# First phase of a Mamba, attention and gate kernel: broadcast loads issued directly behind delta's transfer, batch 0's elementwise work on VectorE, statistics ahead of the constants

## What was changed

SyncE issues `bcb[0]` and `ddb` 0 to 3 of the next batch directly behind delta's transfer, ahead of the store and load of `x_front`; for batch 0 both `bcb` loads go even before delta's transfer. `ddb` 4 and 5 stay at the top of the next iteration. For batch 0 VectorE takes over five elementwise operations of GpSimd (scale and shift by ln1, the sum into `x_front`, the subtraction for delta and the product delta*xc). VectorE takes the statistics of the first tile before it prepares the constants, and ScalarE and GpSimd do their waits and work for the constants later. In iteration -1 ScalarE applies the norm of batch 1 behind delta's softplus of batch 0 and not ahead of it.

```diff
...
                 if s:
-                    bc_load(i, 1)
-                    for j in range(2, 6):
+                    if i > 0:
+                        bc_load(i, 1)
+                    for j in range(4, 6):
                         dd_load(i, j)
...
                     e.dma_start(xh_back, rows_of(xh_dram[i % 4])).then_inc(xh_back_in, 16)
+                if i == -1:
+                    bc_load(0, 0)
+                    bc_load(0, 1)
                 if mid:
...
                     e.dma_start(dd_dram[b % 2].rearrange("(f p) c t -> p f c t", p=P), dd_out).then_inc(dd_sent, 16)
+                    if b > 0:
+                        bc_load(b, 0)
+                    for j in range(4):
+                        dd_load(b, j)
                 if front:
...
                         more_weights()
-                if mid:
-                    bc_load(i + 1, 0)
-                    dd_load(i + 1, 0)
-                    dd_load(i + 1, 1)
                 if back:
...
         def dve_first(e, own):
-            e.wait_ge(w_small, 64)
-            c0 = VEC["bf"][0]
-            e.tensor_scalar(half_bias, vec[:, c0:c0 + 4], 0.5, None, ALU.mult).then_inc(set_bias, 1)
-            c1 = VEC["conv_w"][0]
-            own.up(e.tensor_scalar(conv_half, vec[:, c1:c1 + 10], 0.5, None, ALU.mult))
-            c2 = VEC["in_c"][0]
-            e.tensor_scalar(in_c2, vec[:, c2:c2 + NF], 2.0, None, ALU.mult).then_inc(set_bias, 1)
-            e.wait_ge(exp_A, 1)
-            e.tensor_scalar(A_neg, A_neg, -1.0, None, ALU.mult).then_inc(set_A, 1)
+            def constants():
+                e.wait_ge(w_small, 64)
+                c0 = VEC["bf"][0]
+                e.tensor_scalar(half_bias, vec[:, c0:c0 + 4], 0.5, None, ALU.mult).then_inc(set_bias, 1)
+                c1 = VEC["conv_w"][0]
+                own.up(e.tensor_scalar(conv_half, vec[:, c1:c1 + 10], 0.5, None, ALU.mult))
+                c2 = VEC["in_c"][0]
+                e.tensor_scalar(in_c2, vec[:, c2:c2 + NF], 2.0, None, ALU.mult).then_inc(set_bias, 1)
+                e.wait_ge(exp_A, 1)
+                e.tensor_scalar(A_neg, A_neg, -1.0, None, ALU.mult).then_inc(set_A, 1)
...
                 moments(x_front, f_stats, f_mv).then_inc(f_var, 1)
+
+            def first_front():
+
+                e.wait_ge(h_raw, 1)
+                own.up(e.tensor_tensor(tok(T0), tok(T0), over_tiles(row("ln1_g")), ALU.mult))
+                e.wait_ge(own.sem, own.n)
+                e.tensor_tensor(tok(T0), tok(T0), over_tiles(row("ln1_b")), ALU.add).then_inc(h_ok, 1)
+                e.wait_ge(h_ok, 1)
+                e.wait_ge(xn_ok, 1)
+                e.tensor_tensor(x_front, x_front, tok(T0), ALU.add).then_inc(xh_ok, 1)
...
                 e.tensor_tensor(ln, ln, feat(mid1), ALU.add).then_inc(part_ok, 1)
+                if b == 0:
+                    e.wait_ge(part_ok, 2)
+                    e.tensor_tensor(ln, ln, w_, ALU.subtract).then_inc(d_ok, 1)
+                    e.wait_ge(d_ok, 1)
+                    e.tensor_tensor(w_, ln, xc[0], ALU.mult).then_inc(du_ok, 1)
...
-            for i in range(-2, NB + 2):
+            front_moments(0)
+            constants()
+            first_front()
+            for i in range(-1, NB + 2):
                 s, mid, front, back, gate = (0 <= i + d < NB for d in (0, 1, 2, -1, -2))
...
             e.activation(A_neg, vec[:, c2:c2 + NJ * SG], ACT.Exp).then_inc(exp_A, 1)
-            e.wait_ge(set_A, 1)
-            e.wait_ge(set_bias, 2)
-            e.wait_ge(set_pool, 2)
...
                 s, mid, front, back, gate = (0 <= i + d < NB for d in (0, 1, 2, -1, -2))
+                if i == -1:
+                    e.wait_ge(set_A, 1)
+                    e.wait_ge(set_bias, 2)
+                    e.wait_ge(set_pool, 2)
                 if s:
...
                         back_relu(i - 1, 5)
-                    if u == 8 and front:
+                    if u == 8 and front and i != -1:
                         front_apply(i + 2)
...
                         mid_soft(i + 1)
+                    if u == 9 and i == -1:
+                        front_apply(1)
                     if u == 10 and front:
...
             e.memset(c_state, 0.0).then_inc(c_init, 1)
-            e.wait_ge(w_small, 64)
-            e.wait_ge(set_bias, 2)
             e.wait_ge(set_pool, 1)
-            for f in range(NF):
-                e.wait_ge(c_init, 1)
-                e.tensor_scalar(c_state[:, f, :], c_state[:, f, :], in_c2[:, f:f + 1], None, ALU.add).then_inc(c_init, 1)
+
+            def state_init():
+                e.wait_ge(set_bias, 2)
+                for f in range(NF):
+                    e.wait_ge(c_init, 1)
+                    e.tensor_scalar(c_state[:, f, :], c_state[:, f, :], in_c2[:, f:f + 1], None, ALU.add).then_inc(c_init, 1)
...
                         hC(i, u)
-                    if u == 10 and mid:
+                    if u == 10 and mid and i >= 0:
                         mid_du(i + 1)
-                    if u == 9 and front:
+                    if u == 9 and front and i > -2:
                         front_scale(i + 2)
...
                         front_rms(i + 2)
-                        front_sum(i + 2)
+                        if i > -2:
+                            front_sum(i + 2)
+                        else:
+                            state_init()
                     if u == 14 and back:
```

## What the kernel has to compute

```python
h = layernorm(x, ln1_g, ln1_b)                     # x is already layer-normed once
xz = rmsnorm(h, rms_w) @ in_proj_w
xi, z = jnp.split(xz, 2, axis=-1)
xc = silu(causal_conv(xi, conv_w) + conv_b)        # 4 taps
dbc = xc @ x_proj_w
delta = jax.nn.softplus(dbc[..., :dt_rank] @ dt_proj_w + dt_proj_b)
Bm, Cm = dbc[..., dt_rank:dt_rank + N], dbc[..., dt_rank + N:]    # N = 16 states
deltaA = jnp.exp(delta[..., None] * A)
BX = (delta * xc)[..., None] * Bm[:, :, None, :]
h = dA * h + bx                                    # over time, for each feature and state
y = (jnp.einsum('ben,bn->be', h, c) + D_param * xc) * silu(z)
```

## The kernel as it stood

| | |
|---|---|
| time, median of 3 runs | 1724.57 us |
| profiled execution | 1722.45 us, span 1720.6 us |
| busy, of the span | PE 81%, DVE 68%, ACT 51%, POOL 40% |
| POOL L868 hb<-ddb,bcb, 128x1024 f32, x128 | mean 2403 ns; idle before it 128.4 us, of it 82.5 for DMA ddb<-dd |
| DVE L503 scan, x224 | mean 1213 ns; idle before it 81.0 us, of it 73.4 for POOL hb L868 |
| DVE L506 hb<-psum,bcb, 128x1024 f32, x112 | mean 1225 ns |
| dd<-dd_out, x8, 1024 KB | 4.0 us from issue to landing |
| ddb<-dd, x64, 512 KB | 8.9 us from issue to landing |

### Its profile

How to read it: one execution, slowest core, us unless ns; L and a number is a source line. 1 busy time by engine, 2 the same in 40 slices (tenths; PEclk the granted TensorE clock), 3 DMA queues, 4 the chain that set the end, 5 groups by cost and what they waited for, 6 DMA issues and landing times. The chain is left out here.

```text
span 1720.6 us, 17276 instructions
## 1 busy us (share of the span) xinstructions
PE 1392.9 (81%) x5520; PEld 659.7 (38%) x5520; DVE 1165.9 (68%) x1819; ACT 885.4 (51%) x1512; POOL 696.3 (40%) x407
## 2 busy tenths in 40 slices
PE   2332677979798989899973889999999999999994
PEld 1100343545444454545531223434443434343432
DVE  1296978978887888883125787676767667666325
ACT  3545456657574847453210465556555554645533
POOL 3466777859595967671313221212112121200000
PEclk9666788989999999999985799999999999999997
DMA  4424124151515151601035332423332332320034
GB/s 150 156 72 161 61 91 155 54 179 39 207 40 196 37 195 35 190 25 37 13 90 130 75 84 67 99 63 92 69 82 69 88 74 63 75 62 2 27 115 153
DMA packets 93785, 158.03 MB, mean 92 GB/s; under 512 B 8592, under 2 KB 74704, under 8 KB 90576
## 3 DMA queue, kind: packets, MB, share of 16 engines
q1 hardware_dynamic: 93696, 156.94, 30.8%
HBM read 110.91 MB, written 46.01 MB: 91 GB/s over the span
## 5 line engine op out<-in xcount | busy, mean ns | idle before, releaser
L1232 DVE TENSOR_REDUCE mx<-psum 128x1 f32<-128x512 f32 x512 | 345.4, 687 | 210.3 <-PE psum L1717 208.1
L1483 ACT ACTIVATE pw<-psum 128x512 f32<-128x512 f32 x512 | 300.2, 597 | 317.1 <-PE psum L1732 316.1
L868 POOL TENSOR_TENSOR hb<-ddb,bcb 128x1024 f32<-128x1024 f32 x128 | 304.9, 2403 | 128.4 <-DMA ddb<-dd 82.5
L503 DVE TENSOR_TENSOR_SCAN psum<-psum,hb 128x512 f32<-128x512 f32 x224 | 261.6, 1213 | 81.0 <-POOL hb L868 73.4
L1717 PE MATMUL psum<-kp,qp 96*128 96x512 bf16 x512 | 204.8, 401 | 45.8 <-DVE mx L1232 24.9
L694 ACT ACTIVATE psum<-ddb,A_neg 128x512 f32<-128x512 f32 x256 | 165.5, 680 | 132.7 <-DVE hb L506 68.8
L1732 PE MATMUL psum<-qp,kp 99*128 99x512 bf16 x512 | 197.5, 387 | 7.3 <-ACT pw L1483 6.0
L1625 POOL TENSOR_TENSOR rstd<-rstd,neg_half 128x4 f32<-128x4 f32 x16 | 16.3, 1019 | 410.8 <-DVE rstd L1217 410.8
L1743 PE MATMUL psum<-pw,v_sb 128*32 128x512 f32 x1024 | 138.1, 611 | 3.6 <-DVE ot L1256 2.3
L506 DVE TENSOR_TENSOR hb<-psum,bcb 128x1024 f32<-128x1024 f32 x112 | 137.2, 1225 | 3.9
L928 PE MATMUL psum<-back,w 128*128 128x512 f32 x256 | 115.3, 605 | 8.3 <-ACT back L710 8.3
(11 more groups left out here) (184 smaller groups left out, 2165.4 us busy)
## 6 DMA issues: line engine op xcount, KB each, us to landing
ddb<-dd SPq DMA_DIRECT2D x64, 512.0 KB, 8.9
bcb<-bc SPq DMA_DIRECT2D x32, 512.0 KB, 7.8
parts<-parts_sb SPq DMA_DIRECT2D x96, 128.0 KB
dd<-dd_out SPq DMA_DIRECT2D x8, 1024.0 KB, 4.0
qp<-parts SPq DMA_DIRECT2D x32, 256.0 KB, 7.7
kp<-parts SPq DMA_DIRECT2D x16, 384.0 KB, 4.6
x_front<-x_dram SPq DMA_DIRECT2D x8, 512.0 KB, 3.9
xh<-x_front SPq DMA_DIRECT2D x8, 512.0 KB, 2.9
```

The source lines that it names most:

```text
L503: e.tensor_tensor_scan(to[:, g, :], a[:, g, :], h[:, g, :], 0.0, ALU.mult, ALU.add).then_inc(scan_ok, 1)
L868: e.tensor_tensor(hb[n % NHB], ddb[k % NSLOT][:, 1:2, :].to_broadcast([P, 2, L]), bcb[q][:, 0, :, :], ALU.mult).then_inc(bx_ok, 1)
L1232: used.up(e.tensor_reduce(mx[u % 2][:, n:n + 1], bank(used.n % 2), AXIS.X, ALU.max))
L1483: e.activation(pw[n % NPW], bank(5 + n % 2), ACT.Exp, scale=HD ** -0.5).then_inc(exp_ok, 1)
```

## On the chip

The kernel now needs 3.7% less time.

The changed kernel takes 1659.78 us (median of 4 runs, 1658.89 to 1660.36) where the kernel before takes 1724.38 us. The ratio is 0.9626, with a 95% interval of 0.9609 to 0.9642: 64.6 us or 3.7% less.

What follows compares the result with a forecast made beforehand. In the first phase VectorE was taken to set the pace, waiting mostly for operands of a batch's first scan; 19 us at the start plus 26 at the boundaries made 45 us saved, hence 1680 us, range 1662 to 1696.

Steps and rivals of the forecast that it cites:

- Idle time at the boundaries: VectorE's idle time before a batch's first scan, about 41 us over six later boundaries; 26 us of it counted as saved.
- The deduction for TensorE: At batch boundaries, TensorE's xi product for the next batch would stand before the output product: 2 us lost each time.
- The deduction for ScalarE: In batches with a gate, ScalarE's turned front and first decay would take 1 to 2 us more.
- The start: Batch 0's serial chain up to the first scan at 84.40 us: first scan at 65 to 66 us, about 19 us saved.
- The rival: GpSimd's products and VectorE's work slow each other, TensorE's chain lengthens, gains vanish: 1728 us; slower given 0.03.

## Looking back

### Why the forecast was right on the direction and too small

**What the outcome rests on.** The kernel got 64.6 us faster (1724.4 to 1659.8 us), and most of it comes from where SyncE issues the loads of the next batch's delta, B and C. With this new order alone the kernel took 1667.6 us against 1722.3 us; with all of the change but this order it took 1713.8 us. Before, these loads stood in the one queue behind the store of `x_front`, which went out 10.7 us after delta's transfer at each of six boundaries, and behind that store's landing. So they landed after VectorE had ended its batch, and it sat idle for 3.5 to 10.5 us at each of six boundaries. Now they are issued as soon as delta has landed, and the next batch's first scan follows directly on the last one's work. The kernel before bears this out by itself: at the seventh boundary, into the last batch, there is no `x_front` left to store, the first loads of delta went out 4.7 us after its transfer (686.79 to 691.53), and VectorE had no gap.

**Idle time at the boundaries: right.** I read 41 us off the trace as the sum of the six boundary gaps. The way from the first scan of the phase to the last shrank by 44.4 us (696.8 to 652.4), in the changed kernel and, to 0.3 us, in the kernel with only the loads reordered (652.1). VectorE's waits for GpSimd's product fell by 40.6 us (52.9 to 12.3, the start left out).

**The deduction for TensorE: wrong in sign.** I took off 2 us for each boundary, because TensorE's xi product used to run inside the gap and would now stand in front of the output product. That happened at the first two boundaries only: the output product of batch 0 starts at 148.39 us, 1.9 us after its operand is ready at 146.47, and that of batch 1 starts 1.3 us late (229.18 to 230.45). From batch 2 on TensorE is there first and waits for the operand itself, 1.7 to 2.1 us in batches 2 to 5. What I left out is what the gap did to TensorE. Before, it had no work for 7.2 us, and its product then ran at a granted clock of 0.50 at first, a mean of 0.71 later, and took 6.72 us; without the gap it runs at 1.00 and takes 3.62 us. So in batch 0 the 1.9 us of queueing are paid and 3.1 us come back; in batches 1 to 4 the product takes 3.6 to 3.7 us as well, while in batches 5 and 6 it still takes 5.4 and 5.8 us, at a mean granted clock of 0.69 and 0.64. VectorE's wait for this product fell from 13.4 us to 5.2 us over the phase: 12 us of loss were forecast and 8.2 us were gained. I had this wait before me (2.18 us in batch 0) and read it as TensorE's amount of work. That the clock after the gap made this wait was shown on its own: six useless products put in the gap of the old kernel, in five of the eight batches, brought the product to 3.72 us and this wait over the phase to 2.7 us, and made the kernel 9.4 us faster (1712.9 against 1722.3).

**The deduction for ScalarE: wrong.** I took off 1 to 2 us in the batches with a gate, for the turned front and the first decay. In the changed kernel the decays of batch 3 start at 307.98 us, and VectorE, with the gate's state to update, is free for the scan at 309.45. The work fits beside VectorE's own, and over the phase VectorE's waits for decays, the very first aside, are 7.7 us where they were 7.5:

```profile
305.94 1.33 DVE L575 SCALAR_TENSOR_TENSOR c_state<-psum,c_state 128x512 f32<-128x512 f32 x2 [0.68 <-PE psum L958]
...
307.31 2.22 DVE L577 SCALAR_TENSOR_TENSOR c_state<-c_state,late 128x1024 f32<-128x1024 f32 x1
...
307.98 2.51 ACT L714 ACTIVATE psum<-ddb,A_neg 128x512 f32<-128x512 f32 x4
...
309.45 2.33 DVE L523 TENSOR_TENSOR_SCAN psum<-psum,hb 128x512 f32<-128x512 f32 x2
```

These two deductions, 12 us for TensorE and 3 for ScalarE, took 15 us off the 41 and are the failed step: 26 us were forecast between the first and the last scan, and 44.4 were measured. The sum of what was measured: the waits for GpSimd's product and for the output product fell by 40.6 + 8.2 = 48.8 us, small waits grew by 0.6, and VectorE's own work grew by 3.8 (busy 591.8 us before, 595.6 now), which leaves 44.4. I had no term for this growth. The update of the gate's state alone grew by more than that: five of them took 6.9 us together and take 12.1 now. The one in the lines above, L577, takes 2.22 us while GpSimd works; the kernel before has the same update at 345.60 us in 1.22 us, with GpSimd idle.

**The start: the size about right, two steps in it wrong.** I forecast 19 us (first scan at 65 to 66 us) and it came 17.3 us sooner, at 67.06. The norm came out as said (last scaling at 17.92 us against "about 19"). I also said that delta and its product would be 3 us cheaper on VectorE and delta's transfer would go out near 52 us. It went out at 56.05: alone the two operations take 1.2 us each, but batch 1's norm was moved so that GpSimd scales it at the very same time, and the two took 3.25 and 3.24 us. From the end of the operation ahead of them to delta's transfer it is 6.6 us (49.46 to 56.05), where GpSimd before needed 5.6 (60.52 to 66.09). The second wrong step hid the first. I had delta's operands in place near 64 us, some 7 us after the issue of their loads; GpSimd's first product did start at 63.89, but because the loads, issued at 60.06, took only 3.8 us. That the 64 came out is luck.

VectorE's 4 us of this collision cost nothing: the operands were there at 63.89, and the first decay came at 66.27, behind ScalarE's work on batch 1's norm. GpSimd's side is on that path: its scale and shift of batch 1 took 2.55 and 3.20 us where alone they take 2.34 each, which makes an estimated 1.1 us. With GpSimd held back until VectorE was done, VectorE's two took 1.23 and 1.22 us, but batch 1's norm came later for it, and the first scan started at 67.77 us; what the start would be with neither the collision nor this delay stays open. The Trainium skill names the sharing in "GPSIMD Engine Reference", section "Specifications": GpSimd's way into SBUF is shared with VectorE, which matters for VectorE's instructions with two SBUF inputs. These operations have two, and the trace agrees (3.25 against 1.23 us); the scans, which read one operand from PSUM, have a mean of 1213 ns in both kernels.

**The rival.** The way to a slower kernel was that GpSimd and VectorE slow each other and TensorE's chain grows. It did not come about. The first half is real but small (3.8 us of added work on VectorE from the first scan to the last, an estimated 1.1 us at the start); the second half went the other way.

The second phase only moved forward: from the last scan to the end of the span it is 939.4 us before and 938.9 us after.

### What to carry to other kernels

In a queue that works in order, put a load that an engine's next stage waits for directly behind the transfer it depends on, and a store whose source is ready late behind it; here that alone gave 54.7 of some 63 us. When a gap is closed, don't assume that the work which used to lie in it is now added to the path: look at the granted clock of what follows the gap, since an idle TensorE pays for the gap a second time. And before moving work from GpSimd to VectorE, see what GpSimd will do at that moment, and which engine would be last once it is moved.

### What the runs showed of the hardware

- Filling TensorE's idle time with useless products made a kernel faster: 12 instructions in 5.31 us in the gap took the following product from 6.72 to 3.72 us at a granted clock of 1.00 instead of 0.50 to 0.71.
- VectorE's operations with both operands in SBUF took 3.25 us instead of 1.23 us beside GpSimd's elementwise operations, and GpSimd's own took 2.55 and 3.20 us there (2.34 us in the kernel before); that makes GpSimd's side of the collision the smaller one. Each of VectorE's two ended 1.1 us behind the GpSimd operation beside it (52.74 against 51.66 us, 56.01 against 54.94), about the 1.2 us that it takes alone, as if it did its work once GpSimd was done; no run shows that by itself.
